# Experts on gathered tiles in place of every expert on every token

### Which function is being tuned?

```python
B, N, C = feats.shape
f = _l2norm(feats.reshape(B * N, C))
attn = jax.nn.softmax(jnp.matmul(f, f.T) / TEMPERATURE, axis=-1)
feats_fcm = f * W_BLEND + jnp.matmul(attn, f) * (1.0 - W_BLEND)
...
logits = x @ gate_w + gate_b
probs = jax.nn.softmax(logits, axis=-1)
idx = jnp.argmax(probs, axis=-1)
prb = jnp.take_along_axis(probs, idx[:, None], axis=1)[:, 0]
pos = (jnp.cumsum(one_hot, axis=0) * one_hot).sum(-1).astype(jnp.int32) - 1
kept = pos < C
hmid = jax.nn.relu(jnp.einsum('ecd,edf->ecf', buf, w1) + b1[:, None, :])
ybuf = jnp.einsum('ecf,efd->ecd', hmid, w2) + b2[:, None, :]
y_tok = ybuf[idx, pos_g] * (prb * kept)[:, None]
y = jnp.nan_to_num(y, nan=0.0, posinf=10000.0, neginf=-10000.0)
...
h = _layernorm(h + _L0_attn_ref(h), axis=-1)
h = _layernorm(h + _L0_ffn_ref(h, ...), axis=-1)
```

### What does the change do?

After the change no expert runs inside the attention loop. Each token's normalized row becomes a record of 66 values: 64 values as half-precision high and low parts, the token's number and its gate weight. GpSimd scatters the records by indirect DMA to a table in DRAM, in which each expert has its own region. The blocks form two rounds (0 to 4, and 5 and 6). Behind the last attention 39 tiles of 128 records (25 and 14) are loaded from the table, each at an address that is read from a table on the chip; each tile runs through the one expert that it belongs to, and GpSimd scatters its 128 results to DRAM by token number. The results of a round are read back, and the final norm runs over a round at once. Squares and row scalings move from VectorE and GpSimd to ScalarE, and the post-processing of a block is spread over the next attention.

```diff
+ROUND_BLOCKS = [range(0, 5), range(5, NB)]
+NR = len(ROUND_BLOCKS)
+PARTS = [slice(r.start * GW, r.stop * GW) for r in ROUND_BLOCKS]
+RTOK = [len(r) * BLK for r in ROUND_BLOCKS]
+RTILES = [(n + E * 127) // 128 for n in RTOK]
+RTILE0 = [sum(RTILES[:r]) for r in range(NR)]
+NTILE = sum(RTILES)
+STRIDE = [-(-n // 128) * 128 for n in RTOK]
+RECORD = 66
+FILL = 35
+FILLS = [-(-(E * STRIDE[r] + 128 * RTILES[r]) // (128 * FILL)) for r in range(NR)]
+SROWS = [n * 128 * FILL for n in FILLS]
+NOWHERE = 1 << 20
+LOADS = 5
...
+            for g, tiles in enumerate(TILE_GROUPS):
+                r = tile_round(tiles[0])
+                if tiles[0] == RTILE0[r]:
+                    sp.wait_ge(s_tab, r + 1)
+                    sp.wait_ge(sc_row[r], 16 * GW * len(ROUND_BLOCKS[r]))
+                    if r == 0:
+                        sp.wait_ge(s_fill, 16 * sum(FILLS))
+                for t in tiles:
+                    start = sp.value_load(tab_s[0:1, t:t + 1], min_val=0, max_val=SROWS[r] - 128)
+                    sp.dma_start(xtile[:, t], records[r][bass.ds(start, 128)]).then_inc(ld_x[g], 16)
+            for r in range(NR):
+                sp.wait_ge(sc_y[r], 16 * RTILES[r])
+                q = PARTS[r]
+                sp.dma_start(y_all[:, q].rearrange("p w d -> p (w d)"),
+                             results[r].rearrange("(p w) d -> p (w d)", p=ROWS)).then_inc(ld_y[r], 16)
...
+            def scatter_rows(j):
+                r = tile_round(0) if j in ROUND_BLOCKS[0] else 1
+                pool.wait_ge(s_slot, j + 1)
+                pool.wait_ge(s_lo, j + 1)
+                pool.wait_ge(s_hi, j + 1)
+                pool.wait_ge(s_wt, j + 1)
+                if j == 0:
+                    pool.wait_ge(s_fill, 16 * sum(FILLS))
+                    pool.wait_ge(s_ids, 1)
+                for w in range(j * GW, (j + 1) * GW):
+                    nc.gpsimd.indirect_dma_start(
+                        records[r], bass.IndirectOffsetOnAxis(slot[:, w:w + 1].bitcast(U32), 0), record[:, w], None,
+                        bounds_check=SROWS[r] - 1, oob_is_err=False).then_inc(sc_row[r], 16)
+            def scatter_results(t):
+                r = tile_round(t)
+                pool.wait_ge(s_yv, t + 1)
+                nc.gpsimd.indirect_dma_start(
+                    results[r], bass.IndirectOffsetOnAxis(xtile[:, t, D:D + 1].bitcast(U32), 0), ytile[:, t], None,
+                    bounds_check=RTOK[r] - 1, oob_is_err=False).then_inc(sc_y[r], 16)
+            for j in range(NB - 1):
+                length_root(j)
+                norm_root(j)
                 dropped(j)
+                if j:
+                    scatter_rows(j - 1)
+            last = NB - 1
+            scatter_rows(last - 1)
+            length_root(last)
+            scatter_results(0)
+            norm_root(last)
+            dropped(last)
+            for t in range(1, 9):
+                scatter_results(t)
+            scatter_rows(last)
+            for t in range(9, NTILE):
+                scatter_results(t)
...
+            def take_columns(t):
+                act.wait_ge(s_T, t + 1)
+                if t >= 3:
+                    act.wait_ge(s_H, t - 2)
+                nc.scalar.copy(xh[:, t % 3], pX[t % 2]).then_inc(s_xt, 1)
+            def relus(t, e):
+                act.wait_ge(s_H, t + 1)
+                if t >= 3:
+                    act.wait_ge(s_Y, t - 2)
+                for k in range(FC):
+                    nc.scalar.activation(hm[:, t % 3, k], pS[:, t % 3, k * 128:(k + 1) * 128], ACT.Relu,
+                                         bias=eb1s[:].rearrange("p (e k) -> p e k", k=FC)[:, bass.ds(e, 1), k]
+                                         ).then_inc(s_relu, 1)
...
-            def hidden(j, p, slot):
-                for i in range(4):
-                    if p:
-                        pe.wait_ge(s_relu, add(j * E * FC, 4 * p - 3 + i))
-                    o = pS[:, i, 0:BLK]
-                    e, k = 2 * p + i % 2, (i // 2) * 128
-                    for r in KEYS:
-                        MM(o[r], ew1h[:, e, k + r.start:k + r.stop], xhl[:, slot], start=True, stop=False)
-                    for r in KEYS:
-                        ins = MM(o[r], ew1l[:, e, k + r.start:k + r.stop], xhl[:, slot], start=False, stop=True)
-                    ins.then_inc(s_l1, 1)
-            def outputs(j, p):
-                pe.wait_ge(s_relu, add(j * E * FC, 4 * p + 4))
-                pe.wait_ge(s_part, add(j * 4, p + 1))
-                for i in range(4):
-                    h, c = i % 2, i // 2
-                    ins = MM(pR[h * D:(h + 1) * D, 1 + p % 2, 0:BLK], ew2[:, FC * (2 * p + h) + c],
-                             hm[p % 2][:, i], start=(c == 0), stop=(c == FC - 1))
-                ins.then_inc(s_l2, 1)
...
+            def turn_tile(t):
+                for g, tiles in enumerate(TILE_GROUPS):
+                    if t == tiles[0]:
+                        pe.wait_ge(ld_x[g], 16 * len(tiles))
+                if t >= 2:
+                    pe.wait_ge(s_xt, t - 1)
+                pe.transpose(pX[t % 2], x16[:, t, 0:128], ident16[:]).then_inc(s_T, 1)
+            def hidden(t, e):
+                pe.wait_ge(s_xt, t + 1)
+                if t >= 3:
+                    pe.wait_ge(s_relu, FC * (t - 2))
+                for k in range(FC):
+                    o, q = pS[:, t % 3, k * 128:(k + 1) * 128], slice(k * 128, (k + 1) * 128)
+                    MM(o, ew1h[:, bass.ds(e, 1), q].rearrange("p a f -> p (a f)"), xh[:, t % 3], start=True, stop=False)
+                    i = MM(o, ew1l[:, bass.ds(e, 1), q].rearrange("p a f -> p (a f)"), xh[:, t % 3],
+                           start=False, stop=True)
+                i.then_inc(s_H, 1)
+            def outputs(t, e):
+                pe.wait_ge(s_relu, FC * (t + 1))
+                if t >= 2:
+                    pe.wait_ge(s_yv, t - 1)
+                w2_of = ew2[:].rearrange("p (e k) d -> p e k d", k=FC)
+                for k in range(FC):
+                    MM(pY[t % 2], hm[:, t % 3, k], w2_of[:, bass.ds(e, 1), k].rearrange("p a d -> p (a d)"),
+                       start=(k == 0), stop=False)
+                MM(pY[t % 2], ones_row[:], b2r[:, bass.ds(e, 1)].rearrange("p a d -> p (a d)"),
+                   start=False, stop=True).then_inc(s_Y, 1)
...
+            for i in range(NTILE + 2):
+                if i < NTILE:
+                    if i == RTILE0[tile_round(i)]:
+                        pe.wait_ge(s_tab, tile_round(i) + 1)
+                    turn_tile(i)
+                    experts[i] = pe.value_load(tab_e[0:1, i:i + 1], min_val=0, max_val=E - 1)
+                if 1 <= i <= NTILE:
+                    hidden(i - 1, experts[i - 1])
+                if i == 1:
+                    post_sums(last)
+                if i == 3:
+                    positions(last - 1, True)
+                if i == 11:
+                    post_cols(last)
+                if i == 13:
+                    post_gate(last)
+                if i == 16:
+                    positions(last, False)
+                if i == 18:
+                    round_counts(1)
+                if i == 19:
+                    queue_bases()
+                if i >= 2:
+                    outputs(i - 2, experts.pop(i - 2))
...
+            def post_slots(j):
+                r = 0 if j in ROUND_BLOCKS[0] else 1
+                blk = slice(j * GW, (j + 1) * GW)
+                dve.wait_ge(s_hot, j + 1)
+                count = incl[:, j % 2, :, GW - 1]
+                if j == ROUND_BLOCKS[r][0]:
+                    step(V.tensor_copy(cum[:, j], count))
+                else:
+                    step(V.tensor_tensor(cum[:, j], cum[:, j - 1], count, ALU.add))
+                dve.wait_ge(s_pos, j + 1)
+                step(V.tensor_tensor(slot_base[:], pPos, packed_at("offset", ROWS)[:, r * E:(r + 1) * E], ALU.add))
+                step(V.tensor_tensor(slot_at[:, 0], incl[:, j % 2], bc(slot_base[:], GW), ALU.add))
+                step(V.tensor_tensor(slot_at[:, 1], slot_at[:, 0], ohe[:, :, blk], ALU.mult))
+                step(V.tensor_reduce(slot_sum[:], slot_at[:, 1].rearrange("p e w -> p w e"), AX.X, ALU.add))
+                V.tensor_copy(slot[:, blk], slot_sum[:]).then_inc(s_slot, 1)
...
+                    if j and p == 1:
+                        post_blend(j - 1)
+                    if j > 1 and p == 2:
+                        post_weight(j - 2)
+                    if j and p == 3:
+                        post_length(j - 1)
+                    if j > 1 and p == 4:
+                        post_slots(j - 2)
+                    if j and p == 5:
+                        post_center(j - 1)
+                    if j and p == 6:
+                        post_variance(j - 1)
+                    if j == NB - 1 and p == 7:
+                        tile_table(0)
+                    if j and p == 9:
+                        post_low(j - 1)
...
+            def take_tile(t):
```

(175 more changed lines are left out.)

713 lines of the change are left out of this document (262 added, 451 removed).

### Where does the old version spend its time?

How to read it: one execution, slowest core, us unless ns; L and a number is a source line. 1 busy time by engine, 2 the same in 40 slices (tenths; PEclk the granted TensorE clock), 3 DMA queues, 4 the chain that set the end, 5 groups by cost and what they waited for, 6 DMA issues and landing times.

```text
span 393.9 us, 6831 instructions
## 1 busy us (share of the span) xinstructions
PE 319.2 (81%) x2305; PEld 167.4 (42%) x2305; DVE 291.6 (74%) x658; ACT 222.2 (56%) x380; POOL 91.3 (23%) x103
## 2 busy tenths in 40 slices
PE   1039853479999689999999999999999999999710
PEld 1037632344454344455445544553454345545210
DVE  3497777755979937688767876787678767876984
ACT  1048563555666355566556655675567656897600
POOL 1000000000106113251416141614161416144111
PEclk9999975557999989999999999999999999999965
DMA  7680000000000000000000000000000000000242
GB/s 176 157 139 2 0 1 1 2 0 2 0 2 0 2 0 2 0 2 1 2 2 0 2 1 2 0 2 2 0 2 0 2 2 0 2 0 2 54 128 63
DMA packets 5468, 7.44 MB, mean 19 GB/s; under 512 B 2808, under 2 KB 4176, under 8 KB 5440
## 3 DMA queue, kind: packets, MB, share of 16 engines
q1 hardware_dynamic: 4792, 5.29, 6.0%
q10 hardware_dynamic: 648, 1.77, 1.9%
HBM read 4.65 MB, written 2.41 MB: 18 GB/s over the span
## 4 chain that ended last, share of the span: by engine, by line
PE 47%; issue 6%; ACT 6%; DVE 4%; POOLq 0%; POOL 0%; DVEq 0%; ACTq 0%
PE pR L880 10%; PE pR L985 7%; PE pS L866 6%; PE pS L868 5%; PE pS L974 5%; PE pS L976 5%; ACT ex L626 2%; ACT ex L681 2%; PE pR L927 2%; PE pR L933 1%; PE pR L897 1%; PE pR L913 1%; PE pR L900 1%; PE pR L906 1%; ACT msk L667 1%
## 5 line engine op out<-in xcount | busy, mean ns | idle before, releaser
L626 ACT ACTIVATE ex<-pS 128x896 f32<-128x896 f32 (+1 forms) x91 | 80.6, 890 | 65.3 <-PE pS L868 64.7
L1379 DVE TENSOR_TENSOR esum<-esum,ex 128x896 f32<-128x896 f32 x77 | 88.0, 1143 | 28.9 <-ACT ex L626 24.2
L880 PE MATMUL pR<-ex,f 128*64 128x448 f32 x336 | 78.3, 546 | 1.3 <-ACT ex L626 1.3
L866 PE MATMUL pS<-QH,KHL 128*64 128x448 f16 x350 | 65.0, 363 | 2.9 <-DVE KHL L1229 2.2
L868 PE MATMUL pS<-QL,KHL 128*64 128x448 f16 x350 | 64.1, 360 | 0.0
L974 PE MATMUL pS<-xhl,ew1h 128*64 128x448 f16 x224 | 44.8, 365 | 0.0
L976 PE MATMUL pS<-xhl,ew1l 128*64 128x448 f16 x224 | 43.7, 361 | 0.0
L681 ACT ACTIVATE ex<-pS,eb1s 128x448 f32<-128x448 f32 x56 | 31.3, 640 | 15.3 <-PE pS L976 11.8
L681 ACT ACTIVATE ew1s<-pS,eb1s 128x448 f32<-128x448 f32 x56 | 31.2, 639 | 11.2 <-PE pS L976 11.2
L866 PEld LDWEIGHTS pS<-QH,KHL 128*64 128x64 f16 x350 | 20.2, 111 | 27.7 <-issue 16.4
L420 POOL TENSOR_TENSOR ps_small<-ps_small,half_neg 112x4 f32<-112x4 f32 x14 | 15.7, 1122 | 66.0 <-DVE ps_small L1311 38.8
(11 more groups left out here) (198 smaller groups left out, 523.3 us busy)
## 6 DMA issues: line engine op xcount, KB each, us to landing
ew<-in_L_ffn_w SPq DMA_DIRECT2D x3, 512.0 KB, 6.4
out_h<-xn SPq DMA_DIRECT2D x12, 112.0 KB
img<-in_x SPq DMA_DIRECT2D x6, 196.0 KB
img<-in_x ACTq DMA_DIRECT2D x6, 196.0 KB
out_h<-xn SPq DMA_DIRECT2D x12, 56.0 KB
pk<-in_packed ACTq DMA_DIRECT2D x1, 380.0 KB, 5.3
pk<-in_packed SPq DMA_DIRECT2D x1, 263.0 KB, 2.8
out_h<-xn SPq DMA_DIRECT2D x6, 28.0 KB
```

Of the source, the lines that this page charges most:

```text
L626: nc.scalar.activation(o, i, ACT.Exp, scale=1.0 / (SPLIT * SPLIT)).then_inc(s_exp, 1)
L866: MM(o[r], KHL[:, k0 + r.start:k0 + r.stop], QH[:, bass.ds(j * BLK, BLK)], start=True, stop=False)
L880: i = MM(pR[t * D:(t + 1) * D, 0, 0:BLK], f2[:, 2 * p + t], ex[:, p % NE, t], start=(p == 0), stop=(p == LAST - t))
L1379: i = V.tensor_tensor(esum[:], esum[:], ex[:, p % NE], ALU.add)
```

### What were the times without the change?

| | before |
|---|---|
| median of 3 runs | 403.47 us |
| profiled execution | 395.73 us, span 393.9 us |
| TensorE busy | 319.2 us (81%) |
| VectorE busy | 291.6 us (74%) |
| ScalarE busy | 222.2 us (56%) |
| GpSimd busy | 91.3 us (23%) |
| first and last exponential | start at 89.8 and 337.0 us |
| granted TensorE clock, mean | 0.923 |

### What was expected?

TensorE was taken to bound the kernel where the change acts: attention ends at 267 us, 62 us of tiles and 3 for the table reach 332, and 20 for the end give 352; predicted 354 us, range 328 to 392.

### Did it help?

The kernel now needs 4.0% more time.

The changed kernel takes 415.27 us (median of 10 executions, 410.68 to 424.14), the one before 403.54 us (10 executions, 394.80 to 407.49). The executions of either kernel fall into a fast and a slow group, and the ratio of the fast ones is 1.040, 95% interval 1.033 to 1.046, while the two medians stand at 1.029. The changed kernel is slower either way (its shortest execution is longer than the longest before), where 354 us had been forecast.

The account below looks back on a forecast made before the run.

Parts of the forecast that it names:

- its stretch from the end of attention to the last tile: Behind the seventh attention: from its end at 267 us, 62 us of tiles and 3 for the second round's table, to 332.
- Five expert stages leave the loop, so the seventh attention ends some 73 us earlier: Attention loop: four expert pairs a block, about 14.5 us, go from five stages; the end at 337.7 us moves 73 us earlier.
- 267: End of the seventh attention in us, with 2 us allowed in all for post-processing moved into the attention.
- A tile takes 1.6 us: Tile phase behind attention: 1.6 us for each of 39 tiles with the waits between engines, 62 us.
- a separate way to 375 us: Tile phase: TensorE falling to half clock between small tiles would by itself give about 375 us; no separate chance given.
- TensorE's work in a tile is about 1.4 us: Each tile: a transpose, four half-precision products and three float32 ones of 0.25 us, about 1.4 us on TensorE.
- Last tile at 332 after 62 us of tiles and 3 for the table: Tile phase: 39 tiles at 1.6 us and 3 us for the second round's table put the last tile at 332 us.
- An indirect transfer holds GpSimd 1.3 us, 3 us would make it slow: GpSimd's indirect transfers: estimated 1.3 us each; at 3 us or more the kernel would take 416 us, slower chance 0.08.
- the rival: GpSimd behind attention: 43 indirect transfers of 3 us or more take 129 us, kernel 416 us; slower chance 0.08.
- The count of 43: Number of indirect transfers GpSimd issues; at 3 us or more each they take 129 us behind 267.
- 20 us behind the last tile: Kernel end: landing and reading back, VectorE's final passes and a store, partly overlapping, counted as 20 us, to 352.
- the 416 us of the slower outcome: Kernel time if 43 indirect transfers hold GpSimd 3 us or more each, 129 us behind 267, plus 20; slower chance 0.08.

### Why was the prediction wrong?

The main cause: the change pays back in one serial piece behind the last attention what it saves in front of it. Up to the end of the seventh attention it saves 71.3 us; behind it the kernel takes 142.3 us instead of 54.8, 87.5 us more. The piece is long because 39 tiles of 128 tokens cost TensorE 2.11 us each at half clock, 82 us in all, and because 34 us of stops and of the last block's post-processing, for which the forecast had 3, stand in a row with them. The step of the prediction that failed is its stretch from the end of attention to the last tile: 65 us forecast, 116.5 measured.

- "Five expert stages leave the loop, so the seventh attention ends some 73 us earlier": right, 71.3 us measured. A period fell from 39.6 to 26.4 us. In the run that moved only the first round's sums, whose start-up ran at full clock at first, attention ended at 266.7 us, where 267 was forecast.
- "A tile takes 1.6 us": this is the first term that failed. It was summed from products at full clock. In the tiles the granted clock is 0.50 (1.2 GHz), a tile takes 2.11 us, and TensorE is busy for 19.9 of 20 us. That is 20 us more over 39 tiles. Half clock had been named only as a separate way to 375 us, which prices it rightly (21 us over the forecast), but not as the likely case. With eight pairs of wide throw-away products in each tile the clock stayed at 1.00 and the tile's own products took 1.30 us; so half clock costs up to 0.81 us a tile, 32 us. Without wide products that dense no run held the clock, and how far the hand-overs between engines would then set the pace was not measured.
- "TensorE's work in a tile is about 1.4 us": fair for full clock (1.19 in the one whole tile that ran at it when only the wait before the tiles was filled, 1.30 between the wide throw-away products). But the work shrinks far less than the token count: one expert pair on 448 tokens took 3.5 us before, and 39 tiles take 82 us where seven blocks of four such pairs took 98. At full clock four float32 passes of 64 columns (128 x 128 weights) take 0.54 us, and four of 448 columns (128 x 64 weights) in attention 0.76: seven times the columns for 1.4 times the time. While the tiles run, a weight load is in flight for 17.4 us of 20. With the second product in bfloat16 the part behind attention was 8.9 us shorter.
- "Last tile at 332 after 62 us of tiles and 3 for the table": from the first tile to the last tile's scaling it is 107.7 us. Beyond the 82 of the tiles, 13.9 are stops and most of the rest is TensorE's part of the last block's post-processing (about 9 us of products), also at half clock. The first tile came 8.8 us after the attention, where I had none; 6.5 of them are the loading of the first five tiles, which waits for block 4's rows to land. Both the 8.8 and a stop of 5.9 come from scatters standing in GpSimd's queue ahead of what others need: with only the order of that queue changed, 14.3 us went away and the kernel was at 1.013 (1.005 to 1.021) of the one before.
- "An indirect transfer holds GpSimd 1.3 us, 3 us would make it slow": the price was right (one every 1.27 us), and the rival did not happen. The count of 43 was short: block 5's four row scatters also run behind the attention (from 298.7 us), 47 in all, and it is these four that stand ahead of the power for which the fifth tile's stop lasts. The queue hurt by its order and not by its length.
- "20 us behind the last tile": 25.8 measured, for the same steps. Moving the first round's sums there as well made it 37.9 and the whole 4 us longer.

From 267 to 352 I had 85 us for the part behind attention. The missing 57 are 8.8 before the tiles, 19.9 of the tile's pace, 22.8 of stops and post-processing in the phase beyond the 3 of the forecast, and 5.8 at the end. That the time came out near the 416 us of the slower outcome, to which I gave a chance of 0.08, is chance: it had been worked out from another cause. The range of 328 to 392 was too narrow: its terms allowed for hand-overs inside a tile, but for no stop of one engine in the queue of another.

The Trainium skill, "TensorE: Matmul & The Clock Gate", section "HAM oscillation — how this bites in real kernels", ties the fall of the clock to stretches in which TensorE idles, such as waits for DMA. The changed kernel's trace agrees as far as its own fall goes, at 283 us in the wait for the first tile's load. The runs go further: with that wait filled, or taken away by the order of GpSimd's queue, the clock fell all the same, and once with no wait over 0.5 us before it. So the wait alone does not explain the half clock of the tiles.

### What carries over to other kernels?

Work that is cut by routing must be priced again in its new shape: here a product on a seventh of the columns took 0.7 of the time, and a stage full of small products can run at half clock for its whole length, so take the price of a tile at half clock unless a stage of the same shape shows otherwise. Moving work from a loop in which it overlaps to a serial end trades hidden time for open time; list the waits of that end one by one. On an engine that works in order, a scatter is no background task: what others wait for goes ahead of it.

### What did the runs show of the hardware?

- The clock fell with TensorE at work: from 1.00 to 0.50 within the first two tiles when the wait before the tiles was filled or had gone, and within eight tiles with two pairs of 448-column products in each (34 in the fifth) and no wait over 0.5 us; with eight pairs a tile it stayed at 1.00 for 110 us. With two pairs a tile TensorE was busy for all of 100 us at half clock, and the clock did not come back.
- An indirect scatter of 128 rows takes GpSimd 0.97 to 1.0 us, one every 1.27 us, and lands 2.1 us after its issue. The Trainium skill, "DMA: Bandwidth & Descriptors", section "Anatomy of one DMA — SWDGE (gpsimd) path", fits a transfer issued from GpSimd as about 2.0 us and a term of its size; the trace agrees (2.1 us for 32 KB).
- Loads whose address SyncE reads from a table on the chip follow each other every 1.1 us (25 of them in 27.8 us), so a group of five is complete 6.5 us after the first is issued.
- The clock row can be wrong at the start: the page of the changed kernel says full speed for its first 27 slices, but eight equal products of the start-up take 1.73 us (at 29.87) where they took 0.97 in the profile of before (at 30.10).
